# Second attention of a two-layer block: own weights for q, k, v and output, and 64x64 products four at a time

## Chip, cores and metric

The kernel is one program on the 8 cores of one Trainium2 chip. Each core works on 16 of the 128 sequences, and the cores exchange nothing. The time is the device time of the slowest core in microseconds (us). All matrix products are made by TensorE (PE in the profile). VectorE is DVE, ScalarE is ACT, GpSimd is POOL, and SyncE (SP) issues most of the transfers.

## The reference, cut to what matters

```python
for layer in (0, 1):                       # x, ctx: (128 sequences, 64 tokens, 128)
    x = x + tanh(g_xattn[layer]) * attention(layernorm(x), ctx, mask)
    x = x + tanh(g_ffn[layer]) * experts(layernorm(x))

# layer 0: 16 heads of 8, 32 experts of 64 and a shared one, 8 chosen per token
# layer 1, the attention that changes: 16 heads of 64
q = z @ Wq.T                               # Wq (1024, 128)
k, v = split(ctx @ Wkv.T)                  # Wkv (2048, 128)
o = softmax(q @ k.T / 8) @ v               # per head: 64 x 64 scores
y = o @ Wout.T + b_out                     # Wout (128, 1024)
# layer 1 experts: 8 of 512, 2 chosen per token
```

Everything is fp32. Where the kernel wants the speed of fp32r products it splits both factors into a high and a low part and adds three products (high by high, high by low, low by high).

## The kernel before, in words

A core's 1024 tokens are eight tiles of 128 tokens, or four pairs of tiles (`N = PAIRS = 4`, 256 tokens a pair). Four stages follow each other: `attention_0`, `experts_0`, `attention_1`, `experts_1`. Within a stage each engine has its own list of instructions in a fixed order written out by hand, and semaphores order the engines against each other.

`attention_0` is the first attention (plain fp32). Beside it the kernel makes absorbed weights for the second one. `make_mn` (L779, products on L786 and L787) forms for each of 16 heads M = Wq.T Wk and N = Wv.T Wout, 128x128 each, as fp32 products over 64 rows of the array; the Wq, Wk side lies on partitions 0 to 63 and the Wv, Wout side on 64 to 127. `mn_high` (ACT) and `mn_low` (DVE) take them out of PSUM and split them. GpSimd normalizes the probabilities (`normalize`, L471) and makes the low parts of the first experts' weights (`weights_low`, L476). TensorE puts its scores on L739, its weighted values on L765 (four products 32 columns wide, side by side in the array), its output placement on L775 (64 columns wide) and its transposes on L751.

`experts_0` ends with the first steps of the next stage: `next_g` (L917) makes g = M z for pair 0 in eight chunks of 512 columns, through `make_g` (L355, products L360 to L362) and `keep_g` (L365).

`attention_1`, for each pair: `score` (L1377) puts the mask into PSUM with an fp32r product (L1384) and adds ctx g, one full 128x128 fp32 load of g against 64 columns of ctx for each tile, sequence and pair of heads (L1390). `softmax_shift`, the exponential, `denominators` and GpSimd's `normalize` (L1180) follow, then `turn_probs` (transposes, L1398). `make_u` (L1371, products L1373 to L1375) multiplies ctx with the turned probabilities. `output` (L1402, products L1406 to L1408) multiplies 16 heads of N with u. Every result that enters a split product is copied by ACT (high part) and subtracted by DVE (low part, L1246). The lists FIRST, MIDDLE and LAST (L1093 to L1095) interleave the g chunks of the next pair with the u chunks of this one over four or five PSUM banks. GpSimd also loads and splits two chunks of the last stage's weights per pair (`load`, `split`, L1185 to L1193).

`experts_1` uses the split weights and reuses the buffer of g for the spread routing weights.

An fp32 matmul call is two MATMUL records and two weight loads in the trace; an fp32r call and a transpose are one of each.

Of the kernel before, what the change touches and what calls it, by code (L numbers as in the profile page):

```python
# [24 lines left out]
P = 128  # L25
# [11 lines left out]
HEADS = 16  # L37
MASKED = 2.0 ** 100
# [279 lines left out]
class FrontA:  # L318


    def __init__(self, nc, s, ctx):
# [6 lines left out]
        self.g_mm, self.g_ready = sem("g_mm"), sem("g_ready")  # L328
# [3 lines left out]
        self.g = ctx.enter_context(nc.sbuf_tensor("fa_g", [P, HEADS // 2, 4, 2, S], F32))  # L332
# [12 lines left out]
    def high_part(self, act, k, bank):  # L345
        act.wait_ge(self.zT_mm, k + 1)
        if k > 0:
            act.wait_ge(self.g_mm, 8 * k)
        act.activation(self.zT_hi[:, :], bank, ACT.Copy, bias=0.0).then_inc(self.zT_hi_ready, 1)
# [5 lines left out]
    def make_g(self, pe, c, bank):  # L355
        for half in range(2):
            h = 2 * c + half
            dst = bank[:, half * 2 * P:(half + 1) * 2 * P]
            m_hi, m_lo = self.s.m_hi[:, h * D:(h + 1) * D], self.s.m_lo[:, h * D:(h + 1) * D]
            pe.matmul(dst, m_hi, self.zT_hi[:, :], start=True, stop=False)  # L360
            pe.matmul(dst, m_hi, self.zT_lo[:, :], start=False, stop=False)
            last = pe.matmul(dst, m_lo, self.zT_hi[:, :], start=False, stop=True)  # L362
        last.then_inc(self.g_mm, 1)

    def keep_g(self, act, k, c, bank):  # L365
        act.wait_ge(self.g_mm, 8 * k + c + 1)
        act.activation(self.g[:, c, :, :, :].rearrange("p b h i -> p h b i"), bank.rearrange("p (h b i) -> p h b i", h=2, b=4),
                       ACT.Copy, bias=0.0).then_inc(self.g_ready, 1)


def attention_0(nc, s, a):
# [4 lines left out]
    with ExitStack() as ctx:  # L376
# [6 lines left out]
        def sem(name):  # L383
# [23 lines left out]
        loaded, loaded_too, mn_loaded, rest_loaded = sem("loaded"), sem("loaded_too"), sem("mn_loaded"), sem("rest_loaded")  # L407
        gates_loaded, ctx_loaded = sem("gates_loaded"), sem("ctx_loaded")
        zeroed, consts, gates = sem("zeroed"), sem("consts"), sem("gates")
        mn_mm, mn_hi_ready, mn_ready = sem("mn_mm"), sem("mn_hi_ready"), sem("mn_ready")  # L410
# [11 lines left out]
        wq1, wk1, wv1, wo1 = [s.fa.g[rows, at:at + 4, :, :, :].rearrange("p a b h i -> p (a b h i)").rearrange("p (h d) -> p h d", d=D)  # L422
                              for rows in (slice(0, 64), slice(64, P)) for at in (0, 4)]
# [9 lines left out]
        mn_in = [(wq1, a["wq1"]), (wk1, a["wk1"]), (wv1, a["wv1"]), (wo1, a["wo1"])]  # L433
        mn_banks = [turned[:, 0, :], turned[:, 1, :], late[:, :]]

        def product_mn(c):

            at = HEADS * D * (c % 2) + 4 * D * (c // 2)
            return mn_banks[c % 3], s.mn_hi[:, at:at + 4 * D], s.mn_lo[:, at:at + 4 * D]
# [6 lines left out]
        def _(sp):  # L446
# [6 lines left out]
            for dst, src in mn_in:  # L453
                sp.dma_start(dst, src).then_inc(mn_loaded, 16)
# [4 lines left out]
            sp.dma_start(s.ctx[:, :, :], a["ctx"]).then_inc(ctx_loaded, 16)  # L459
# [3 lines left out]
            sp.wait_ge(ctx_loaded, 16)  # L463

        @block.gpsimd
        def _(pool):
# [10 lines left out]

            def constants():
# [9 lines left out]
            pool.memset(s.c_hi[:, :, :, :].bitcast(F32), 0.0)  # L488
            pool.memset(s.c_lo[:, :, :, :].bitcast(F32), 0.0)
# [3 lines left out]
            pool.drain()  # L493
            constants()
            for i in range(N):
                normalize(i)
                weights_low(i)
            weights_low(N)

        @block.vector  # L500
        def _(dve):
# [33 lines left out]
            def mn_low(k):  # L535
                product, hi, lo = product_mn(k)
                dve.wait_ge(mn_hi_ready, k + 1)
                dve.tensor_tensor(lo, product, hi.bitcast(F32), ALU.subtract).then_inc(mn_ready, 1)

# [1269 lines left out]
```

## Time and profile before

| | us |
|---|---|
| median of three runs | 421.25 (420.5 to 422.6) |
| profiled execution, its own time | 417.96 |
| its span, slowest core (core 1) | 416.2 |
| fastest core | 405.4 |
| TensorE busy, core 1 | 365.7 (88% of the span) |
| TensorE weight loads | 302.9 (73%) |
| VectorE busy | 293.3 (70%) |
| ScalarE busy | 231.0 (56%) |
| GpSimd busy | 127.1 (31%) |

A busy TensorE is not one at its peak, as its records overlap: what one record costs in a row of them is the distance from one start to the next. In the rows below a timeline line is: start, duration, engine, source line, operation, destination and sources by the program's names, shape, and the number of records merged into the line; in brackets the idle time before it and what ended that. The page's clock row is the granted TensorE clock, 1.00 for 2.4 GHz and 0.50 for 1.2 GHz.

### The profile page before, as it was taken

The numbers are of one execution on the slowest core, as the hardware profiler recorded it, in microseconds if no ns is written. First come the engines' busy times: TensorE is split into PE (matmuls) and PEld (weight loads), VectorE is DVE, ScalarE is ACT, GpSimd is POOL, SyncE is SP. The second block draws the span as 40 slices with busy tenths as digits, with TensorE's granted clock in tenths as the row PEclk, the third lists the DMA queues.
The fourth block names the chain that finished last, engine by engine and source line by source line (L and its number), as shares of the span: only waits on it lengthen the run. The fifth ranks groups of instructions, "written<-read, shape, count | busy, mean of one in ns | idle before, by whom it ended". The sixth has DMA issues, their size and how long they took to land. (4 is left out here: it accounts for less than half of the span.)

```text
span 416.2 us, 6059 instructions; the slowest of 8 cores (405.4 to 416.2 us)
## 1 busy us (share of the span) xinstructions
PE 365.7 (88%) x2122; PEld 302.9 (73%) x2122; DVE 293.3 (70%) x601; ACT 231.0 (56%) x396; POOL 127.1 (31%) x99
## 2 busy tenths in 40 slices
PE   2657889659998999999889999989989989999995
PEld 1445667537786777777779989979967868888883
DVE  3449478896858758636876758764795969777776
ACT  2563876633564554553572663821257857777771
POOL 3026164351544654431162922711530000000000
PEclk9988898886999999999999999965899989999999
DMA  5950122000000000003011020110001400141000
GB/s 158 206 181 14 52 65 63 2 2 0 0 2 2 2 0 0 2 0 102 0 52 50 9 94 2 52 50 0 2 0 57 148 1 2 48 139 43 1 2 25
DMA packets 7454, 16.97 MB, mean 41 GB/s; under 512 B 2032, under 2 KB 2672, under 8 KB 7168
## 3 DMA queue, kind: packets, MB, share of 16 engines
q1 hardware_dynamic: 5840, 12.32, 10.2%
q0 software_dynamic: 1152, 4.19, 3.2%
q8 instruction: 17, 0.28, 0.3%
q10 hardware_dynamic: 432, 0.07, 0.1%
q14 instruction: 13, 0.11, 0.1%
HBM read 16.03 MB, written 0.56 MB: 40 GB/s over the span
## 5 line engine op out<-in xcount | busy, mean ns | idle before, releaser
L963 POOL TENSOR_TENSOR e_hidden_lo<-e_hidden,e_hidden_hi 128x512 fp32r<-128x512 f32 x32 | 41.6, 1301 | 56.8 <-ACT e_hidden_hi L976 56.5
L1601 ACT ACTIVATE e_active<-e_up,b_sb 128x512 f32<-128x512 f32 x64 | 43.9, 690 | 20.8 <-PE e_up L1566 18.5
L1632 DVE TENSOR_TENSOR e_hidden_lo<-e_active,e_hidden_hi 128x512 fp32r<-128x512 f32 x64 | 43.8, 690 | 15.5 <-ACT e_hidden_hi L1592 13.6
L1043 DVE TENSOR_TENSOR e_raised<-e_up,e_gated 128x512 f32<-128x512 f32 (+1 forms) x34 | 23.4, 689 | 26.0 <-PE e_up L889 19.6
L1390 PEld LDWEIGHTS a_scores<-ctxT_sb,fa_g 128*128 128x128 f32 x256 | 37.9, 227 | 0.9
L1390 PE MATMUL a_scores<-ctxT_sb,fa_g 128*128 128x64 f32 x256 | 36.8, 307 | 0.0
L986 ACT ACTIVATE e_gated<-e_gate 128x512 f32<-128x512 f32 (+1 forms) x34 | 20.2, 594 | 25.4 <-PE e_gate L889 25.4
L1180 POOL TENSOR_TENSOR a_probs<-a_probs,a_rden 128x512 f32<-128x512 f32 x16 | 17.2, 1097 | 54.9 <-DVE a_rden L1237 54.9
L976 ACT ACTIVATE e_hidden_hi<-e_hidden 128x512 fp32r<-128x512 f32 x34 | 21.3, 628 | 19.8 <-DVE e_hidden L1025 19.6
L1592 ACT ACTIVATE e_hidden_hi<-e_active 128x512 fp32r<-128x512 f32 x48 | 30.0, 626 | 0.0
L1340 ACT ACTIVATE a_probs<-a_probs 128x1024 f32<-128x1024 f32 x8 | 8.5, 1058 | 34.0 <-DVE a_probs L1230 34.0
L1564 PE MATMUL e_up<-zT_hi,w_hi 128*128 128x512 f32 x64 | 26.0, 406 | 1.0 <-PEq L1120 1.0
L1565 PE MATMUL e_up<-zT_lo,w_hi 128*128 128x512 f32 x64 | 25.4, 397 | 0.0
L1566 PE MATMUL e_up<-zT_hi,w_lo 128*128 128x512 f32 x64 | 25.2, 395 | 0.0
L471 POOL TENSOR_TENSOR a_probs<-a_probs,a_rden 128x1024 f32<-128x1024 f32 x8 | 15.2, 1901 | 32.5 <-DVE a_rden L525 32.5
L739 PE MATMUL a_scores<-a_kz,a_qm 128*128 128x256 f32 x64 | 21.1, 487 | 3.2 <-ACT a_qm L617 3.2
L1025 DVE TENSOR_TENSOR e_hidden<-e_spread,e_raised 128x512 f32<-128x512 f32 x32 | 21.8, 680 | 0.0
L1228 DVE TENSOR_REDUCE a_top<-a_scores 128x16 f32<-128x1024 f32 x8 | 9.7, 1217 | 15.2 <-PE a_scores L1390 15.2
L739 PEld LDWEIGHTS a_scores<-a_kz,a_qm 128*128 128x128 f32 x64 | 15.0, 247 | 6.6 <-ACT a_qm L617 3.9
L1406 PE MATMUL late<-a_u_hi,mn_hi 128*128 128x256 f32 x64 | 19.2, 300 | 0.0
L1407 PE MATMUL late<-a_u_lo,mn_hi 128*128 128x256 f32 x64 | 18.8, 294 | 0.0
L887 PE MATMUL e_gate<-zT_hi,w_hi 128*128 128x512 f32 (+1 forms) x34 | 14.7, 431 | 4.7 <-PEq L376 4.7
(285 smaller groups left out, 1073.0 us busy)
## 6 DMA issues: line engine op xcount, KB each, us to landing
a_staging<-in_w_moe POOLq DMA_DIRECT2D x8, 512.0 KB, 3.9
fa_g<-f_rows SPq DMA_DIRECT2D x16, 256.0 KB, 4.9
a_staging<-in_w_moe SPq DMA_DIRECT2D x5, 640.0 KB, 4.1
fa_g<-in_wq SPq DMA_DIRECT2D x1, 512.0 KB, 10.1
fa_g<-in_wk SPq DMA_DIRECT2D x1, 512.0 KB, 11.8
fa_g<-in_wv SPq DMA_DIRECT2D x1, 512.0 KB, 13.4
fa_g<-in_wo SPq DMA_DIRECT2D x1, 512.0 KB, 15.3
ctx_sb<-in_ctx SPq DMA_DIRECT2D x1, 512.0 KB, 11.0
```

Of the source, the lines that this page charges most:

```text
L739: last = pe.matmul(scores[:, t, half, :, b, :], q, kz[:, 2 * t + b, :, :], start=True, stop=True)
L963: pool.tensor_tensor(hidden_lo[:, g % RING, :], hidden[:, g % RING, :], hidden_hi[:, g % RING, :].bitcast(F32), ALU.subtract).then_inc(hid ...
L976: act.activation(hidden_hi[:, g % RING, :], hidden[:, g % RING, :], ACT.Copy, bias=0.0).then_inc(hidden_hi_ready, 1)
L1025: dve.tensor_tensor(hidden[:, g % RING, :], spread[:, j % 2, :], raised[:, g % 2, :], ALU.mult).then_inc(hidden_ready, 1)
L1043: dve.tensor_tensor(raised[0:m, g % 2, :], up[0:m, g % 2, :], gated[0:m, g % 2, :], ALU.mult).then_inc(raised_ready, 1)
L1390: last = pe.matmul(scores[:, t, r, b, :], fa.g[:, r, 2 * t + b, :, :].rearrange("p h i -> p (h i)"), s.ctxT[:, at:at + S], start=False, st ...
L1564: pe.matmul(up[:, q % 4, :], w_hi, z_hi, start=True, stop=False)
L1565: pe.matmul(up[:, q % 4, :], w_hi, z_lo, start=False, stop=False)
L1566: pe.matmul(up[:, q % 4, :], w_lo, z_hi, start=False, stop=True).then_inc(up_mm, 1)
L1592: act.activation(hidden_hi[:, g % RING, :], active[:, g % 4, :], ACT.Copy, bias=0.0).then_inc(hi_ready, 1)
L1601: act.activation(active[:, q % 4, :], up[:, q % 4, :], ACT.Gelu, bias=s.b1[:, q:q + 1]).then_inc(active_ready, 1)
L1632: dve.tensor_tensor(lo, active[:, g % 4, :], hi.bitcast(F32), ALU.subtract).then_inc(lo_ready, 1)
```

## The change

The absorbed weights are gone. `Wq`, `Wkv` and `Wout` come in as one array of 4096 columns (`w_attn`), and GpSimd splits it into `attn_hi` and `attn_lo` during `attention_0` (`attention_parts`, four chunks of 1024 columns), together with high and low parts of the transposed context (`context_parts`). The second attention then makes q, keys and values for each pair with split fp32r products (24 records of 256 columns for q, 24 for the keys, 12 of 512 columns for the values). Scores are 64x64x64 fp32 products per head: the head's place in a pair of heads picks the rows of the array and the PSUM bank, the other index picks the columns, so that four neighbours use the four 64x64 quarters. The weighted values are made in the same way. Probabilities are no longer split, and the output product runs over 8 pairs of heads instead of 16 heads.

Number of TensorE records for a pair in the middle, before and after: scores 64 and 128 (plus 4 for the mask in both), g 48 and q 24, keys 0 and 24, values 0 and 12 (512 columns), u 24 (512 columns) and weighted values 128, output 48 and 24, transposes of probabilities 16 in both.

Core of the diff:

```diff
@@ attention_0, sync queue
-            for dst, src in mn_in:
-                sp.dma_start(dst, src).then_inc(mn_loaded, 16)
+            for k in range(2):
+                sp.dma_start(attn_staging[:, k, :], a["w_attn"][:, k * 1024:(k + 1) * 1024]).then_inc(attn_loaded[k], 16)
...
-            sp.dma_start(s.ctx[:, :, :], a["ctx"]).then_inc(ctx_loaded, 16)
+            for k in range(2, 4):
+                sp.wait_ge(attn_split, k - 1)
+                sp.dma_start(attn_staging[:, k % 2, :], a["w_attn"][:, k * 1024:(k + 1) * 1024]).then_inc(attn_loaded[k % 2], 16)
@@ attention_0, GpSimd
+            def context_parts():
+                pool.wait_ge(loaded, FIRST)
+                pool.wait_ge(loaded_too, 16 * len(then))
+                pool.tensor_copy(s.cT_hi[:, :], s.ctxT[:, :])
+                pool.drain()
+                pool.tensor_tensor(s.cT_lo[:, :], s.ctxT[:, :], s.cT_hi[:, :].bitcast(F32), ALU.subtract)
+
+            def attention_parts(k):
...
+                pool.tensor_copy(s.attn_hi[:, c], attn_staging[:, k % 2, :])
+                pool.drain()
+                pool.tensor_tensor(s.attn_lo[:, c], attn_staging[:, k % 2, :], s.attn_hi[:, c].bitcast(F32),
+                                   ALU.subtract).then_inc(attn_split, 1)
...
+            context_parts()
             constants()
+            attention_parts(0)
             for i in range(N):
                 normalize(i)
                 weights_low(i)
+                if i < N - 1:
+                    attention_parts(i + 1)
             weights_low(N)
@@ attention_0, TensorE: make_mn(0) to make_mn(3) and their waits are gone, with mn_high and mn_low
-                    pe.wait_ge(mn_loaded, 16 * len(mn_in))
-                    make_mn(0)
                     pe.wait_ge(loaded_too, 16 * len(then))
                 if i + 1 < N:
                     project_qk(i + 1)
-                if i == 0:
-                    make_mn(1)
@@ attention_1, GpSimd
-                for k in range(2 * i, 2 * i + 2):
+                for k in ((0, 1), (2, 3, 4), (5, 6, 7), ())[i]:
                     split(k)
@@ attention_1, TensorE
             def score(i, t):
                 if i > 0:
-                    pe.wait_ge(pT_ready, 4 * i - 1 + t)
+                    pe.wait_ge(o_ready, 4 * i - 2 + 2 * t)
...
+                for c in range(4):
+                    for b in range(2):
+                        tokens = slice(t * P + b * S, t * P + b * S + S)
+                        for p in range(2):
+                            for h in range(2):
+                                rows = slice(64 * h, 64 * h + 64)
+                                last = pe.matmul(scores[64 * p:64 * p + 64, t, h, c * P + b * S:c * P + b * S + S],
+                                                 fa.q[rows, 2 * c + p, tokens], keys[rows, 2 * c + p, tokens],
+                                                 start=False, stop=True, skip_group_check=True)
...
+            def weigh_values(i, t):
+                pe.wait_ge(v_ready, 4 * i + 2 * t + 2)
+                pe.wait_ge(pT_ready, 4 * i + 2 * t + 2)
...
+                                last = pe.matmul(scores[64 * h:64 * h + 64, t, b, pr * S:pr * S + S],
+                                                 values[rows, t, pr * P + h * S:pr * P + h * S + S],
+                                                 pT[rows, t, h, pr * S:pr * S + S], start=True, stop=True)
...
+            for kind, _, c in ORDER[0:8]:
+                if kind == "k":
+                    make_keys(0, c)
+                else:
+                    make_values(0, c)
...
             for i in range(N):
+                pe.wait_ge(fa.q_ready, 4 * i + 4)
+                pe.wait_ge(k_ready, 4 * i + 4)
                 score(i, 0)
...
                 score(i, 1)
                 if 0 < i < N - 1:
                     pe.wait_ge(fa.zT_ready, i + 2)
                 if i > 0:
+                    output(i - 1)
                 if last:
+                    for c in range(V_LATE, 4):
+                        make_values(i, c)
+                    turn_y(i - 1)
                     f1.logits(pe, 0, for_experts)
+                else:
+                    for c in range(4):
+                        make_q(i + 1, c)
+                    if i > 0:
+                        turn_y(i - 1)
+                    for c in range(4):
+                        make_keys(i + 1, c)
+                turn_probs(i, 0)
+                turn_probs(i, 1)
+                weigh_values(i, 0)
+                if not last:
+                    make_values(i + 1, 0)
+                    make_values(i + 1, 1)
+                weigh_values(i, 1)
+                if i < N - 2:
+                    make_values(i + 1, 2)
+                    make_values(i + 1, 3)
+            pe.wait_ge(x_new, N - 1)
+            output(N - 1)
```

q, keys and values share three PSUM banks in turn (`bank_free` waits for the copy of the chunk three before). ACT copies q and keys and turned probabilities, DVE copies values; weighted values are copied high by ACT and low by DVE. In `experts_0` four q chunks (`next_q`) stand where eight g chunks were. In `experts_1` the spread routing weights get a buffer of their own.

## Rows read from the trace of the kernel before

**Rows 1.** Cores view, the whole program: span, mean granted TensorE clock.
```profile
core 0: 406.4 us, clock 0.963
core 1: 416.2 us, clock 0.936
```

**Rows 2.** Busy time by stretch, core 0: us, then each engine, then PEclk.
```profile
192.30:218.30 26.00, 23.11 (x160) 20.30 (x161) 19.01 (x43) 14.78 (x25) 10.41 (x10) 1.00 0.14 44
218.30:246.00 27.70, 27.43 (x209) 25.62 (x207) 19.90 (x30) 15.18 (x28) 14.87 (x12) 1.00 0.18 56
246.00:275.90 29.90, 27.83 (x209) 25.74 (x209) 22.39 (x42) 15.34 (x27) 12.88 (x11) 1.00 0.15 42
275.90:305.70 29.80, 29.00 (x218) 26.73 (x218) 24.97 (x48) 12.12 (x22) 11.35 (x8) 1.00 0.03 13
```

**Rows 3.** Timeline, TensorE of core 0, second pair: start us, duration us.
```profile
218.33 0.40 PE L1384 MATMUL a_scores<-mask_add,pick 128*128 128x512 f32 x1
218.57 1.89 PE L1390 MATMUL a_scores<-ctxT_sb,fa_g 128*128 128x64 f32 x16
220.27 0.48 PE L1384 MATMUL a_scores<-mask_add,pick 128*128 128x512 f32 x1
...
226.69 0.28 PE L1407 MATMUL late<-a_u_lo,mn_hi 128*128 128x256 f32 x1
226.81 0.28 PE L1408 MATMUL late<-a_u_hi,mn_lo 128*128 128x256 f32 x1
```

**Rows 4.** Timeline, TensorE of core 0, first attention: products on parts of the array.
```profile
28.57 0.27 PE L786 MATMUL late<-fa_g 64*128 64x128 f32 x1
28.58 0.27 PE L787 MATMUL a_turned<-fa_g 64*128 64x128 f32 x1
28.68 0.27 PE L786 MATMUL late<-fa_g 64*128 64x128 f32 x1
...
56.81 0.97 PE L775 MATMUL late<-a_v_in,a_heads 128*64 128x64 f32 x16
57.70 2.00 PE L739 MATMUL a_scores<-a_kz,a_qm 128*128 128x256 f32 x8
...
60.49 0.64 PE L765 MATMUL late<-a_probsT,a_vz 128*32 128x128 f32 x16
61.07 1.09 PE L751 MATMUL a_turned<-ident_sb,a_probs 128*128 128x128 f32 x8
```

**Rows 5.** Timeline, TensorE of core 0, first attention: the two waits around the weight products.
```profile
24.48 0.37 PE L786 MATMUL a_turned<-fa_g 64*128 64x128 f32 x1 [2.27 <-DMA fa_g<-in_wo]
...
26.29 1.22 PE L725 MATMUL a_early<-ctxT_sb,a_qk_in 128*128 128x256 f32 x2
...
40.78 0.37 PE L786 MATMUL a_turned<-fa_g 64*128 64x128 f32 x1
...
44.91 1.67 PE L751 MATMUL a_turned<-ident_sb,a_probs 128*128 128x128 f32 x8 [2.96 <-DVE mn_lo L538]
```

**Rows 6.** Timeline, VectorE of core 0, second pair.
```profile
222.58 1.22 DVE L1228 TENSOR_REDUCE a_top<-a_scores 128x16 f32<-128x1024 f32 x1 [2.22 <-PE a_scores L1390]
...
238.20 0.69 DVE L1246 TENSOR_TENSOR a_u_lo<-a_work,a_u_hi 128x512 fp32r<-128x512 f32 x1 [0.18 <-ACT a_u_hi L1309]
```

**Rows 7.** Timeline, GpSimd of core 0, second pair.
```profile
230.85 4.42 POOL L1180 TENSOR_TENSOR a_probs<-a_probs,a_rden 128x512 f32<-128x512 f32 x4 [7.12 <-DVE a_rden L1237]
235.22 1.03 POOL L1191 CAST w_hi<-a_staging 128x1024 fp32r<-128x1024 f32 x1
236.47 2.41 POOL L1193 TENSOR_TENSOR w_lo<-a_staging,w_hi 128x1024 fp32r<-128x1024 f32 x1 [0.22 <-issue]
```

**Rows 8.** Timeline, TensorE of core 1, last pair.
```profile
274.72 3.51 PE L1390 MATMUL a_scores<-ctxT_sb,fa_g 128*128 128x64 f32 x16
```

**Rows 9.** Windows view of core 1, columns as in rows 2.
```profile
280.00:290.00 10.00, 10.00 (x47) 9.81 (x47) 3.92 (x4) 2.03 (x3) 2.04 (x2) 0.50 0.00 0
```

**Rows 10.** Line view of core 0: durations ns min/median/max, first and last start.
```profile
L181 DVE TENSOR_TENSOR larger<-f_groups x2: 591/1834/3078, 85.8 to 123.7; 128x256 f32<-128x256 f32 x2
```

More of the change, by code:

```diff
@@ L1119, in attention_1 @@
     SCALE = 64.0 ** -0.5
+    ORDER = chunks(N - 1)
     with ExitStack() as ctx:
@@ new lines, in make_keys @@
+            def make_keys(i, c):
+                bank_free(("k", i, c))
+                bank = bank_of(("k", i, c))
+                c_hi, c_lo = s.cT_hi[:, 2 * P * i:2 * P * i + 2 * P], s.cT_lo[:, 2 * P * i:2 * P * i + 2 * P]
+                for half in range(2):
+                    w_hi, w_lo = weights(WK + (2 * c + half) * P, P)
+                    dst = bank[:, half * 2 * P:(half + 1) * 2 * P]
+                    pe.matmul(dst, w_hi, c_hi, start=True, stop=False)
+                    pe.matmul(dst, w_hi, c_lo, start=False, stop=False)
+                    last = pe.matmul(dst, w_lo, c_hi, start=False, stop=True)
+                last.then_inc(k_mm, 1)
@@ L1396, in turn_probs @@
                     pe.wait_ge(normed, 4 * i + 2 * t + half + 1)
-                    for pr in range(4 * half, 4 * half + 4):
-                        last = pe.transpose(scores[:, t, pr, :, :].rearrange("p b j -> p (b j)"), probs[:, t, pr * P:(pr + 1) * P],
-                                            s.ident[:, :])
+                    for c in range(4):
+                        at = half * 512 + c * P
+                        last = pe.transpose(scores[:, t, half, c * P:(c + 1) * P], probs[:, t, at:at + P], s.ident[:, :])
@@ L1409, in output @@
+            def output(k):
+                pe.wait_ge(o_ready, 4 * k + 4)
+                for pr in range(8):
+                    w_hi, w_lo = weights(WO + pr * P, P)
+                    pe.matmul(out_sum, w_hi, o_hi[:, pr, :], start=(pr == 0), stop=False)
+                    pe.matmul(out_sum, w_hi, o_lo[:, pr, :], start=False, stop=False)
+                    last = pe.matmul(out_sum, w_lo, o_hi[:, pr, :], start=False, stop=(pr == 7))
                 last.then_inc(out_mm, 1)
@@ L1482, in _ @@
-            output(N - 1, 1)
+                else:
+                    for c in range(4):
+                        make_q(i + 1, c)
+                    if i > 0:
+                        turn_y(i - 1)
+                    for c in range(4):
+                        make_keys(i + 1, c)
+                turn_probs(i, 0)
+                turn_probs(i, 1)
+                weigh_values(i, 0)
+                if not last:
+                    make_values(i + 1, 0)
+                    make_values(i + 1, 1)
```

466 lines of the change are left out of this document (171 added, 295 removed).

## The prediction

> **What bounds the kernel now.** I read the cores view first. The span of a core is 406 us for most and 416.2 for the slowest, and the slowest sets the time [rows 1]. Then I read the busy time by stretch for the second attention, one stretch for each of its four pairs: 26.0, 27.7, 29.9 and 29.8 us, together 113.4, with TensorE busy 23.1, 27.4, 27.8 and 29.0 and no other engine above 25.0 [rows 2]. So from the second pair on this stage is TensorE's list of instructions, end to end, and an edit there is worth what it takes off that list, until the softmax chain beside it is late.
>
> A record's price is the distance between two starts. A 256-column split product costs 0.12 us (226.69 to 226.81), a 512-column one 0.24 (218.33 to 218.57), and half a score step with its mask 1.94 (218.33 to 220.27), which leaves 1.70 for 16 records, 0.106 each [rows 3]. As a check, a pair before the change: four halves 7.8, g 48 x 0.12 = 5.8, u 24 x 0.24 = 5.8, output 48 x 0.12 = 5.8, transposes 16 x 0.11 = 1.8. That is 27.0, against 27.7 measured [rows 2].
>
> In the first attention I looked for what waits for the weight products. TensorE stands 2.27 us for the last of their four transfers, and makes the first group until 26.29. Later it starts the fourth group at 40.78 and can only transpose at 44.91, as VectorE still makes low parts [rows 5].
>
> **The unknown price: a 64x64 record.** The trace has no product on a quarter of the array. The nearest rows are these. Two products on the two row halves start 0.01 us apart, and the next one 0.10 to 0.11 later, so row halves run at the same time, weight load included (28.57 to 28.68) [rows 4]. Four 32-column products side by side take 0.58 us for 16 records (60.49 to 61.07), 0.036 each, the change of array shape after them included. Products 64 columns wide that mostly follow each other on one half take 0.89 for 16, 0.056 each (56.81 to 57.70) [rows 4]. If all four quarters keep the 0.056 pace, a record costs 0.056 / 4 = 0.014. If the four-wide case is the floor it costs 0.036, and if the quarters take turns 0.056. I take 0.025, the middle of the first two: both directions of sharing are shown singly, and 0.014 would ask TensorE to take instructions faster than any row here does. For the range I keep 0.014 and 0.036, and 0.056 is a rival.
>
> The Trainium skill bears on this place: "TensorE: Matmul & The Clock Gate", section "Wait — 56ns, not 53.3ns?", says starts never come closer than about 25 ns however small the product. By that rule 0.014 would be out and 0.025 the best price, so the sum would stay and its low end would rise by some 8 us. The two starts 0.01 us apart speak against it for products on different parts of the array.
>
> **Second attention, a middle pair.** Masks 4 x 0.24 = 1.0. Scores 128 x 0.025 = 3.2. q 24 x 0.12 = 2.9, keys 2.9, values 12 x 0.24 = 2.9, output 2.9. Transposes 1.8. Weighted values 128 x 0.025 = 3.2. Changes of array shape: the 0.58 us of the four-wide group exceed four groups at 0.11 by 0.14, and four changes make 0.6. Transposes of z and y 0.5. Sum 21.9, say 22.0. Waits I put at 1.0: the softmax chain must fit beside it. From the second score step's end that chain is two VectorE passes of 1.2 (the shift and the top, 1.22 each), the exponential, the sum, and GpSimd's four products in 4.42 [rows 6, 7], some 8.9 us in all. TensorE covers it with output, q and keys, 8.7 us. ACT's copies of q and keys are as long as the chunks that they follow and keep pace. So a middle pair takes 23.0: the second pair gains 27.7 - 23.0 = 4.7. The third makes two value chunks less (1.4) and takes 21.6, a gain of 29.9 - 21.6 = 8.3.
>
> **First pair.** It now begins with eight chunks of keys and values (8 x 0.72 = 5.8, and 0.5 for the experts' transposes) and two score steps of 2.1, to 10.5. There is no output to hide the softmax, so VectorE's chain ends at 16.4, GpSimd at 19.3, transposes at 19.7, and weighted values with four value chunks at 26.0. Before it took 26.0 [rows 2]: no gain. The shorter q in `experts_0` gives 24 records less, 2.9 us, on a TensorE that is busy throughout there.
>
> **Last pair.** Output, two late value chunks and the router cover less than the softmax: GpSimd is through at 14.4, transposes at 14.8, weighted values at 18.2. Then come the high and the low copy (0.69 for one low part [rows 6]) behind the router's ranking on VectorE, 20.8, and output 2.9. That is 23.7, and with 1.2 for late normalization 24.9: a gain of 29.8 - 24.9 = 4.9. The stage gains 0 + 4.7 + 8.3 + 4.9 = 17.9.
>
> **First attention.** Removed: the wait for the transfer 2.27, the first group 1.81 (24.48 to 26.29), the third group 1.8 like it, the fourth with its wait 4.13 (40.78 to 44.91) [rows 5]; the second group lay under a wait for ACT. Sum 10.0. Added: GpSimd gets five times a copy and a subtraction of 1024 columns, 1.03 and 2.41 with a gap, 3.7 us [rows 7], 18 in all. They stand in its queue ahead of `normalize`, for which `turn` waits. In steady state they fit in the idle time between two normalizations with under 1 us to spare. On the SP queue the chunks 2 and 3 stand ahead of the experts' third chunk, which has some 15 us. VectorE also suffers: one comparison of 256 elements took 3.08 us while GpSimd subtracted, and 0.59 another time [rows 10]. I take 2.0 off, with bounds of 0 and 6: gain 8.0.
>
> The skill's "SBUF — State Buffer", section "SBUF: two separate sides", says that VectorE and GpSimd lock a shared pair of ports for a whole instruction and the loser fully blocks. By it each of the ten added instructions can cost VectorE up to its 2.4 us, where the sum charges 2.0 in all. The comparison's 3.08 against 0.59 agrees with it.
>
> **Sum on an undisturbed core:** 17.9 + 2.9 + 8.0 = 28.8, so 406.4 becomes 377.6.
>
> **The slowest core.** Core 1 loses 9.8 us against core 0. Its clock was at half in the last pair's scores: 3.51 us for 16 records against 1.89 [rows 3, 8], four times, 6.5 us. TensorE was busy without a break there and the clock still stayed at half [rows 9]. The new scores are 1.6 us instead of 3.4 and dense products follow them, so such a stretch should be shorter. But there are more waits in the first and last pair that can bring it about. I put the slowest core's loss at 5, with bounds of 0 and 9.8: 382.6 against 416.2, 33.6 less. The profiled execution's own 417.96 becomes 384.4. The median of the three runs is 421.25, 3.3 above the profiled one, and I predict from the median: 421.25 - 33.6 = 387.7, or 388.
>
> **Rivals.**
> (A) The forecast, 388. At 0.014 for a record: 0.011 x (512 weighted values + 256 of the 512 score records, the others lie beside VectorE) = 8 less. With no GpSimd cost 2 less and no clock loss 5 less: 374. At 0.036, 0.011 x 900 = 10 more, with the first attention giving only 4: 402.
> (B) Softmax and GpSimd become the bound instead of TensorE. A middle pair has 0.2 us less cover than chain, and GpSimd now splits three chunks in pairs 1 and 2, some 15 to 18 us with its transfers, ahead of the next normalization. If every pair is 2.5 us late: 388 + 10 = 398. For it: the waits of the first pair, where TensorE was busy only 23.1 of 26.0 [rows 2]. Against: GpSimd was idle 7.12 us before its normalization [rows 7].
> (C) The quarters take turns: 0.056 instead of 0.025 on some 940 records, 29 more: 417, 1% faster than before. Against it stand both concurrent rows [rows 4].
> (D) Slower: the clock. Small products on quarters may leave it at half, as it stayed in core 1's scores [rows 9]. At half clock TensorE's work grows by 3.51 / 1.89 = 1.86. The four pairs hold some 82 us of it, so 70 more for the whole stage. From 383, which has no clock loss, the gain of 38 is gone once 54% of the stage runs at half. At 80% it is 439. Against it: the dense products between, 11.6 us a pair.
> That the absorbed weights go and yet the work stays is no case here: the counts of records follow from the code.
>
> **How the numbers follow.** Chances: A 0.60, B 0.20, C 0.12, D 0.08. A and B with their bounds give the range 374 to 407, and leave C and D out. Some 0.5% is what a measurement of this kernel can tell from no change. A, B and half of C, which lies close to that bound, are faster: 0.87. The rest of C is partly the same, 0.05, and partly slower with D: 0.08.
>
> **What would show it.** Score steps: with the mask, 64 records in 1.6 us (0.9 for 0.014, 2.3 for 0.036, 3.6 for C). Weighted values the same. Pairs of about 26, 23, 21.6 and 25 us in the busy time by stretch. The first e_up of the last stage near 278 on an undisturbed core, the first e_gate near 89. B shows as TensorE idle before the transposes, ended by GpSimd. D shows in the clock row of the second attention. A clock near 1.00 with scores at 3.6 us would make me wrong by C, and a first attention no shorter than before by GpSimd's added work.

## The result, and the profile after

The changed kernel takes 386.7 us (median of 4 runs, 385.6 to 388.2) against 421.35 for the kernel before in the same session (420.5 to 422.6): ratio 0.918, 95% interval 0.914 to 0.922. The profiled execution took 388.21. In some runs of these kernels single cores, or all of one die, lose their clock for 10 us or more, as core 1 in [rows 1], and a time below is that of the runs where none did, unless said otherwise. The kernel before takes 410.3 to 412.4 us where none does, so 24 to 26 of the 34.6 us gained, some 6%, do not hang on such a loss.

The cores view and the page after (spans of all eight 378.8 to 386.3):

```profile
core 0: 384.2 us, clock 0.931
...
core 3: 386.3 us, clock 0.925
...
core 6: 378.8 us, clock 0.948
```

```profile
PE 327.3 (85%) x2682; PEld 262.5 (68%) x2682; DVE 285.5 (74%) x569; ACT 214.5 (56%) x364; POOL 141.7 (37%) x107
```

Core 0 went from 406.4 to 384.2, the slowest core from 416.2 to 386.3 [rows 1]. TensorE's busy share fell from 88% to 85%, GpSimd's rose from 31% to 37%. The busy time by stretch of core 0, cut as in [rows 2] (us, then each engine, then PEclk):

```profile
178.90:207.40 28.50, 23.54 (x376) 19.68 (x377) 22.36 (x40) 14.87 (x24) 12.38 (x11) 1.00 0.18 57
207.40:229.20 21.80, 21.12 (x365) 18.77 (x365) 14.59 (x23) 11.80 (x20) 10.17 (x11) 0.92 0.16 50
229.20:253.50 24.30, 18.20 (x359) 16.27 (x357) 21.85 (x41) 11.89 (x20) 17.97 (x14) 0.97 0.22 67
253.50:283.00 29.50, 23.07 (x345) 19.67 (x345) 20.83 (x35) 9.76 (x17) 7.72 (x7) 0.73 0.00 1
```

The four pairs take 28.5, 21.8, 24.3 and 29.5 us. In the first, third and last TensorE is busy 23.5 of 28.5, 18.2 of 24.3 and 23.1 of 29.5. The end of the last stretch is the first e_up at 283.0; measured to that point, before's last pair is 30.8 (306.7 less 275.9). The boundaries of the stages on core 0, first before and then after (TensorE timeline: start, duration):

```profile
97.01 0.77 PE L887 MATMUL e_gate<-zT_hi,w_hi 128*128 128x512 f32 x1 [4.59 <-PEq L376]
...
306.68 0.47 PE L1564 MATMUL e_up<-zT_hi,w_hi 128*128 128x512 f32 x1 [0.97 <-PEq L1120]
```

```profile
85.66 0.76 PE L841 MATMUL e_gate<-zT_hi,w_hi 128*128 128x512 f32 x1 [4.78 <-PEq L376]
...
178.94 0.36 PE L1298 MATMUL a_work<-cT_hi,attn_hi 128*128 128x256 f32 x1 [0.32 <-PEq L803]
...
282.99 0.47 PE L1511 MATMUL e_up<-zT_hi,w_hi 128*128 128x512 f32 x1 [0.32 <-PEq L1060]
```

Second attention began at 192.3 before [rows 2]. The table puts this beside the forecast:

| core 0, us | before | after | change | forecast |
|---|---|---|---|---|
| first attention, to the first e_gate | 97.0 | 85.7 | -11.4 | -8.0 |
| experts_0 with the next q | 95.3 | 93.3 | -2.0 | -2.9 |
| second attention, to the first e_up | 114.4 | 104.0 | -10.3 | -17.9 |
| experts_1 | 99.7 | 101.2 | +1.5 | 0 |
| what the slowest core adds | 9.8 | 2.1 | -7.7 | -4.8 |
| span of the slowest core | 416.2 | 386.3 | -29.9 | -33.6 |

Core 0 reached its first e_gate later than most before, and in the change its own clock holds it up, as shown below. By the median of the eight cores the first e_gate moves from 95.6 to 84.9 (-10.7) and the span from 407.0 to 382.6 (-24.4), and what the slowest core adds to the median goes from 9.2 to 3.7.

A score step is one tile's 64 records behind its two mask products. The steps after (TensorE timeline of core 0):

```profile
207.43 0.79 PE L1321 MATMUL a_scores<-mask_add,pick 128*128 128x512 f32 x2 [0.92 <-DVE a_o_lo L1169]
208.15 1.99 PE L1331 MATMUL a_scores<-a_keys,fa_q 64*64 64x64 f32 x64
...
211.59 1.16 PE L1331 MATMUL a_scores<-a_keys,fa_q 64*64 64x64 f32 x64
...
253.54 1.19 PE L1321 MATMUL a_scores<-mask_add,pick 128*128 128x512 f32 x2 [4.21 <-DVE a_o_lo L1169]
254.67 1.99 PE L1331 MATMUL a_scores<-a_keys,fa_q 64*64 64x64 f32 x64
```

At full clock 64 records take 1.16 us with the last one's length, and their starts lie 0.015 us apart: the first to the last is 0.94 us. At half clock the same step takes 1.99. And TensorE stands 4.21 us ahead of the last pair's first mask until VectorE's low half (`a_o_lo`) is there. What VectorE and GpSimd did in such a wait, at the end of pair 0 (VectorE timeline, then GpSimd's):

```profile
197.49 0.91 DVE L71 TENSOR_SCALAR ln_mean<-ln_mean 128x4 f32<-128x4 f32 x1
198.32 0.15 DVE L72 TENSOR_TENSOR ln_rstd<-ln_rstd 128x4 f32<-128x4 f32 x1
...
198.88 2.24 DVE L92 TENSOR_SCALAR ln_rstd<-ln_var 128x4 int32<-128x4 int32 x1
...
201.67 1.39 DVE L102 TENSOR_TENSOR ln_step<-ln_step,ln_var 128x4 f32<-128x4 f32 x1
```

```profile
197.34 1.03 POOL L1124 CAST w_hi<-a_staging 128x1024 fp32r<-128x1024 f32 x1
198.70 2.39 POOL L1126 TENSOR_TENSOR w_lo<-a_staging,w_hi 128x1024 fp32r<-128x1024 f32 x1 [0.32 <-issue]
...
201.98 1.05 POOL L1124 CAST w_hi<-a_staging 128x1024 fp32r<-128x1024 f32 x1
```

These VectorE operations have four columns: they are the variances and the reciprocal square roots of the next layer normalization, eighteen in a row, called root operations below. One takes 0.15 us when alone. L71 ends at 198.4 (197.49 + 0.91), with GpSimd's copy (197.34 + 1.03), L92 ends at 201.1, with GpSimd's subtraction (198.70 + 2.39), and L102 ends at 203.1, with the next copy (201.98 + 1.05). Behind them stand the value copies and low halves that TensorE needs.

### The profile page after: what moved, and what is told of

The parts are those of the page before. It is cut to its first block and busy times, and to the rows that moved or that the text cites. A ratio compares the mean times of both kernels' runs of the same rounds, so it can differ in the third digit from the quotient of the medians.

```text
span 386.3 us, 7104 instructions; the slowest of 8 cores (378.8 to 386.3 us)
## 1 busy us (share of the span) xinstructions
PE 327.3 (85%) x2682; PEld 262.5 (68%) x2682; DVE 285.5 (74%) x569; ACT 214.5 (56%) x364; POOL 141.7 (37%) x107
## 3 DMA queue, kind: packets, MB, share of 16 engines
q1 hardware_dynamic: 5952, 11.80, 10.3%
## 5 line engine op out<-in xcount | busy, mean ns | idle before, releaser
L938 ACT ACTIVATE e_gated<-e_gate 128x512 f32<-128x512 f32 (+1 forms) x34 | 20.2, 595 | 24.6 <-PE e_gate L843 24.5
L1110 POOL TENSOR_TENSOR a_probs<-a_probs,a_rden 128x512 f32<-128x512 f32 x16 | 16.4, 1048 | 32.0 <-DVE a_rden L1164 32.0
L975 DVE TENSOR_TENSOR e_hidden<-e_spread,e_raised 128x512 f32<-128x512 f32 x32 | 21.8, 680 | 0.0
L1141 DVE COPY a_values<-a_work 128x512 f32<-128x512 f32 x16 | 10.7, 681 | 11.4 <-PE a_work L1311 11.3
L717 PEld LDWEIGHTS a_scores<-a_kz,a_qm 128*128 128x128 f32 x64 | 14.6, 239 | 6.4 <-ACT a_qm L612 3.9
L1126 POOL TENSOR_TENSOR w_lo<-a_staging,w_hi 128x1024 fp32r<-128x1024 f32 x6 | 14.2, 2371 | 8.4 <-issue 8.4
L468 POOL TENSOR_TENSOR w_lo<-a_staging,w_hi 128x1280 fp32r<-128x1280 f32 x5 | 14.6, 2935 | 0.0
L1331 PEld LDWEIGHTS a_scores<-a_keys,fa_q 64*64 64x64 f32 x512 | 11.6, 182 | 4.3 <-issue 4.3
L1511 PEld LDWEIGHTS e_up<-zT_hi,w_hi 128*128 128x128 f32 x64 | 12.1, 190 | 3.6 <-issue 0.6
```

The lines of the kernel that those rows point to most:

```text
L717: last = pe.matmul(scores[:, t, half, :, b, :], q, kz[:, 2 * t + b, :, :], start=True, stop=True)
L938: act.activation(gated[0:m, g % 2, :], gate[0:m, g % 2, :], ACT.Silu, bias=0.0).then_inc(gated_ready, 1)
L975: dve.tensor_tensor(hidden[:, g % RING, :], spread[:, j % 2, :], raised[:, g % 2, :], ALU.mult).then_inc(hidden_ready, 1)
L1511: pe.matmul(up[:, q % 4, :], w_hi, z_hi, start=True, stop=False)
```

## The experiments

The first theory: the second attention falls short of the forecast because VectorE's root operations wait for GpSimd's splits, TensorE then idles, and its clock falls behind the idle time. Its rivals: the records are dearer than they look, VectorE is late by its own work, or GpSimd's queue is. Unless said otherwise a time below compares with 386.7.

**Which quarters run together.** Two kernels change only the order of the products.

```diff
-for c in range(4):
-    for b in range(2):
-        for p in range(2):
-            for h in range(2):
+for p in range(2):
+    for h in range(2):
+        for c in range(4):
+            for b in range(2):
```

> The changed kernel (386.7 us) with only the order of the 64x64 products turned round: all 16 products of one quarter of the array, then the 16 of the next, in scores and in weighted values. Same products, same results. Theory (the four quarters run at once, which is why 64 records take 0.94 us): neighbours now share a quarter, so each of the 64 records of a step costs what the kernel before showed for one on a part of the array, 0.056 us; a step takes 3.6 us in place of 0.94, and 16 steps add up to 43 us: 420 to 430 us. Rival (64x64 records simply follow each other at 0.015 us, whichever part they use): a step stays at 0.94 us and the time at 387 us. Between them (only the two column halves or only the two row halves overlap): 1.8 us a step, 400 us.

In the second, neighbours share 64 rows and alternate on the column halves:

```diff
+for h in range(2):
+    for c in range(4):
+        for b in range(2):
+            for p in range(2):
```

> The changed kernel (386.7 us) with the order of the 64x64 products turned so that neighbours use the same 64 rows of the array and take turns on its two column halves; the two row halves no longer alternate. Same products. In the order of the change 64 records take 0.94 us from the first start to the last (0.015 us each), quarter by quarter 3.18 us (0.050). Theory (two quarters in a row overlap whichever they are): 0.025 us a record, 1.6 us a step, 16 steps of 0.65 us more, of which pairs 0 and 2 hide some: 392 to 396 us. Rival (quarters overlap only if their rows differ): 0.050 us a record and about 402 us, as quarter by quarter. Rival (they overlap if their columns differ): 0.015 us and 387 us.

Score steps of both, and of a third kernel that makes each step of weighted values twice (128 records):

```profile
212.05 3.40 PE L1331 MATMUL a_scores<-a_keys,fa_q 64*64 64x64 f32 x64
```

```profile
184.64 1.91 PE L1331 MATMUL a_scores<-a_keys,fa_q 64*64 64x64 f32 x64
```

```profile
195.32 2.10 PE L1353 MATMUL a_scores<-a_pT,a_values 64*64 64x64 f32 x128
```

```diff
-                for c in range(4):
+                for c in [0, 1, 2, 3] * 2:
```

> The changed kernel (386.7 us) with each step of weighted values made twice over (128 records in place of 64, same results), 8 steps. Theory (a record costs 0.015 us and the step is on the path): 0.94 us more for each of 8 steps, 7.5 us in all, 394 us; where a wait for VectorE follows the step (pairs 0 and 2) part of it is hidden, 391 us at the least. Rival (the forecast's 0.025 us a record): 12.8 us, 399.5 us. Rival (TensorE's steps are hidden behind GpSimd and VectorE throughout): 387 us.

Quarter by quarter 64 records take 3.40 us (0.050 apart), with two quarters alternating 1.91 (0.027), with four 1.16 (0.015). A quarter is busy for about 0.05 to 0.06 us per record, as the 0.056 in [rows 4], and the four work at once. The whole kernels take 401.8 us (one run of five; the expectation of 420 to 430 failed), 393.35 and 390.7. That is less than the steps grow: 16 steps by 2.24 us are 36, of which 15 are seen, and 16 by 0.75 are 12, of which 6.7 are seen. For 8 doubled steps by 0.94 it is 4.0 of 7.5. The rate is settled. Where the rest went is not the same in each. In core 0's second attention TensorE is idle for 18.0 us in the change, for 5.2 quarter by quarter and for 18.7 with the doubled steps, and the mean granted clock of the stage is 0.90, 0.99 and 0.97. So quarter by quarter the longer steps fill idle stretches and the clock is higher; with the doubled steps the idle time stays as it was, and what hides the rest is the higher clock alone. With two quarters in turn it is the other way on six of the eight cores: their second pair runs at a clock of 0.77 to 0.81 and takes 27.1 to 28.4 us, where the two with full clock take 23.1.

**GpSimd's splits.** First nearly left out:

```diff
-pool.tensor_copy(hi, staging[:, k % 2, :])
+pool.tensor_copy(hi[:, 0:1], staging[:, k % 2, 0:1])
...
-pool.tensor_tensor(lo, staging[:, k % 2, :], hi.bitcast(F32), ALU.subtract).then_inc(w_split, 1)
+pool.tensor_tensor(lo[:, 0:1], staging[:, k % 2, 0:1], hi[:, 0:1].bitcast(F32), ALU.subtract).then_inc(w_split, 1)
```

> The changed kernel (386.7 us) with the eight splits of w_moe1 on GpSimd in the second attention cut from 1024 columns to one, so most of the expert weights of the last stage are not made; the DMAs and all waits stay. Theory (small VectorE operations of the normalization's roots wait until GpSimd's copy or subtraction of 1024 columns is through, which makes the values and the low halves late at the ends of pairs 0 and 2, and TensorE idle there for 4.7 and 4.2 us, with its clock at half behind each): those VectorE operations fall back to 0.16 us each, both idle stretches nearly vanish, and with the clock 10 to 14 us go: 373 to 377 us. Rival (VectorE is late by the amount and the place of its own work, not by GpSimd's): the operations keep their length and the time stays within 2 us of 386.7. Rival (GpSimd's own queue holds up the normalization of the probabilities, and so the transposes): the gain is at the first transposes of each pair, about 1 us a pair, 383 us.

Most of the last stage's split weights are then not made. It took 373.4 us, 13.3 less. One of the root operations in a line view (durations ns min/median/max), in the change and then in this kernel, and the latter's stretches:

```profile
L92 DVE TENSOR_SCALAR ln_rstd<-ln_var x6: 160/167/2236, 64.0 to 289.4; 128x4 int32<-128x4 int32 x6
```

```profile
L92 DVE TENSOR_SCALAR ln_rstd<-ln_var x6: 158/166/171, 64.1 to 277.3; 128x4 int32<-128x4 int32 x6
```

```profile
179.00:203.50 24.50, 23.19 (x376) 19.76 (x377) 18.35 (x40) 14.87 (x24) 6.66 (x11) 1.00 0.21 66
203.50:225.10 21.60, 19.77 (x365) 17.64 (x365) 14.48 (x23) 11.79 (x20) 6.70 (x12) 1.00 0.24 66
225.10:246.10 21.00, 18.22 (x359) 16.29 (x358) 17.04 (x41) 11.59 (x20) 6.43 (x13) 1.00 0.21 62
246.10:270.90 24.80, 18.81 (x344) 16.13 (x345) 18.76 (x35) 10.06 (x18) 4.23 (x4) 0.93 0.01 1
```

Beyond 0.16 us each, the four-column operations of core 0's second attention last 11.2 us in all in the change and 2.2 here, and what is left is two of 1.0 us and one of 0.7. The pairs take 24.5, 21.6, 21.0 and 24.8 us, 91.9 in all against 104.1. GpSimd's splits cost 12 us of the second attention.

Then the root operations moved behind what TensorE needs:

```diff
                 if i == 0:
                     s.ln.statistics(dve, 4, 4)
-                    s.ln.variance(dve, 4, 4)
-                    s.ln.scale(dve, 4, 4)
...
                     output_low(i, 1, 1)
+                    if i in (0, N - 2):
+                        s.ln.variance(dve, 4 if i == 0 else 0, 4)
+                        s.ln.scale(dve, 4 if i == 0 else 0, 4)
```

> The changed kernel (386.7 us) with the variances and roots of the normalization (VectorE, pairs 0 and 2) moved behind the copies of the values and the low halves of the output. All else is kept. Theory (they stand ahead of what TensorE waits for at the end of pairs 0 and 2): idle stretches of 4.7 and 4.2 us shrink to about 1 us each and the half clock behind them goes too: 376 to 380 us. Rival (the wait only moves: the next normalized tiles come some 5 us later and TensorE waits for their transpose instead, in pair 1 and in the last pair): 384 to 388 us.

```profile
202.56 1.16 PE L1329 MATMUL a_scores<-a_keys,fa_q 64*64 64x64 f32 x64
210.61 0.66 PE L343 MATMUL late<-ident_sb,fa_z 128*128 128x128 f32 x2 [6.89 <-DVE fa_z L114]
...
263.44 1.08 PE L145 MATMUL a_work<-ident_sb,z 128*128 128x128 f32 x4 [9.29 <-DVE z L114]
```

391.6 and 392.5 us (two runs of four): 5 slower, outside both expectations. The first score steps now start without a long wait, but TensorE stands 6.89 and 9.29 us for the next normalized tiles. The rival's mechanism was right and I had set its price too low: what stands last is the chain of the eighteen small operations, 5.8 us long in pair 0 with a single one blocked (for 2.28).

Then the same splits in other places:

```diff
+def splits(chunks):
+    for k in chunks:
+        split(k)
+        if k + 2 < 8:
+            load(k + 2)
 for i in range(N):
-    normalize(i)
-    for k in ((0, 1), (2, 3, 4), (5, 6, 7), ())[i]:
-        split(k)
-        if k + 2 < 8:
-            load(k + 2)
+    if i > 0:
+        pool.wait_ge(shifted, 2 * i + 1)
+    splits(((0, 1), (2,), (5,), (7,))[i])
+    normalize(i)
+    splits(((), (3, 4), (6,), ())[i])
```

> The changed kernel (386.7 us) with the same eight splits on GpSimd in other places: chunks 0 and 1 ahead of the normalization of pair 0's probabilities, 2, 5 and 7 ahead of those of pairs 1, 2 and 3 (each behind the first subtraction of the pair's largest scores), 3 and 4 behind pair 1's, and only 6 behind pair 2's. Nothing is left out. Theory (where the splits are left to one column the time is 373.4 us, and what they cost is that VectorE's root operations wait for them): few of them now meet the roots, so 8 to 12 us go: 375 to 379 us. Rival (the splits cost by their amount, wherever they stand, since they then hold up the normalization of the probabilities): 384 to 389 us.

It took 381.5, 5 less, short of what I expected. In pair 0 a root operation now met GpSimd's normalization (VectorE, then GpSimd):

```profile
192.81 4.05 DVE L67 TENSOR_TENSOR ln_mean<-ln_stats 128x4 f32<-128x4 f32 x1
```

```profile
192.80 4.04 POOL L1110 TENSOR_TENSOR a_probs<-a_probs,a_rden 128x512 f32<-128x512 f32 x4
```

It waited from the first to the end of the fourth of GpSimd's products, 4.05 us, and one such operation did so on each of the eight cores here and in the next kernel (3.8 to 4.5 us). So it is not the splits alone that block, but the normalization too. With the last pair's ranking of experts also moved behind the first low halves, and ScalarE's tanh behind the high ones:

```diff
                     f1.count_before(dve)
-                    f1.choose_two(dve)
                     output_low(i, 0, 0)
                     output_low(i, 0, 1)
-                    f1.weigh_two(dve, 0)
+                    f1.choose_two(dve)
```

> The kernel with the early splits, and in the last pair the low halves of the output's first half placed ahead of the choice of the two experts on VectorE, and the tanh behind the output's high halves on ScalarE. Theory (VectorE is free for the low halves 1.3 us late in the last pair, because the ranking of experts stands ahead of them): 1.3 us less than with the early splits alone, 374 to 378 us. Rival (the last pair ends by the last record of weighted values, 1.3 us behind the others, and by the expert weights that the next stage needs): no difference, or up to 1 us more.

381.2 us, no difference that can be told. The last version lets chunks 1 and 6 wait until the roots are through:

```diff
-    splits(((0, 1), (2,), (5,), (7,))[i])
+    splits(((0,), (2,), (5,), (7,))[i])
     normalize(i)
-    splits(((), (3, 4), (6,), ())[i])
+    if i in (0, N - 2):
+        pool.wait_ge(v_ready, 4 * i + 5)
+    splits(((1,), (3, 4), (6,), ())[i])
```

> As the kernel with the early splits (381.5 us), but chunk 1 and chunk 6 wait until VectorE has copied the first values of the next pair, so that they stand behind the root operations of pairs 0 and 2. Theory (what is left over the 373.4 us of the one-column splits is the root operations that still wait for GpSimd, 4.7 us of them in pair 2, and in pair 0 the normalization of the probabilities that waits for chunk 1): each pair regains 1.5 to 2.5 us, 377 to 379 us. Rival (the rest is in the places where the splits now hold up the normalization, pairs 1 and 3, which stay): 381 us.

375.5 us, 11.2 less than the change with not a column of work left out, and better than expected. The added length of the four-column operations is 2.7 us.

**The clock.** 32 products into an unread place fill the wait at the end of pair 2:

```diff
+if i == N - 2:
+    pe.wait_ge(x_new, i)
+    for _ in range(32):
+        pe.matmul(out_sum, weights(WO, P)[0], s.cT_hi[:, 0:2 * P], start=True, stop=True)
```

> The changed kernel (386.7 us) with TensorE given 32 products of 128x256, whose result nobody reads, at the end of pair 2, where it idles 4.2 us and its granted clock falls to half for 11 us from 251 us on. Theory (the clock falls because of the idle stretch): the engine stays at full clock, and the steps of the last pair that ran at half (two score steps at 1.99 us in place of 1.16, masks, transposes, the start of the output product) take 3 to 4 us less: 383 us. Rival (the clock falls anyway, for another reason than the idle time): 386.7 us. Rival (the added products run over into the waiting scores): up to 2 us more, 389 us.

Stretches of the change, then of this kernel:

```profile
250.00:254.00 4.00, 0.46 (x1) 0.48 (x2) 3.70 (x10) 0.49 (x1) 2.69 (x2) 0.78 0.01 5
254.00:258.00 4.00, 2.77 (x67) 1.96 (x67) 4.00 (x6) 0.00 (x0) 2.99 (x2) 0.50 0.00 0
258.00:262.00 4.00, 4.00 (x71) 3.23 (x72) 2.21 (x3) 1.79 (x3) 0.00 (x0) 0.50 0.01 4
```

```profile
250.00:254.00 4.00, 3.51 (x58) 2.97 (x60) 3.93 (x8) 0.00 (x0) 3.11 (x2) 1.00 0.01 2
254.00:258.00 4.00, 1.31 (x48) 1.14 (x38) 4.00 (x5) 0.00 (x0) 2.64 (x2) 1.00 0.02 4
258.00:262.00 4.00, 4.00 (x88) 3.62 (x87) 3.81 (x4) 2.03 (x3) 0.00 (x0) 1.00 0.02 4
```

The clock stays at 1.00 where it was at 0.50, and on all eight cores the last pair's first score step takes 1.16 us where it took 1.76 to 1.99. But that gives only 1.5 us on core 0's last pair (27.9 from the first mask to the first e_up, against 29.4) and nothing that can be told in the time (386.2). The clock falls again later. Six of the eight cores have it low by the second score step, and cores 0 and 6, which do not, differ in the output product (both behind an idle stretch of 3.70 us), core 0 first:

```profile
274.00:278.00 4.00, 3.08 (x14) 3.11 (x15) 0.77 (x2) 1.02 (x2) 0.00 (x0) 0.50 0.00 0
```

```profile
274.00:278.00 4.00, 3.54 (x26) 3.35 (x27) 0.00 (x0) 0.71 (x3) 0.00 (x0) 1.00 0.00 0
```

From the product's first record to the first e_up core 0 takes 5.8 us and core 6 3.4, and core 6's last pair is 25.2 us, the others' 27.6 to 29.0. So the second fall, ahead of the output product, costs 2.4 us. The same filling there, on top of the best version:

```diff
+for _ in range(24):
+    pe.matmul(out_sum, weights(WO, P)[0], s.cT_hi[:, 0:2 * P], start=True, stop=True)
 output(N - 1)
```

> As the kernel with chunks 1 and 6 behind the roots, with 24 products of 128x256 that nobody reads on TensorE in the idle stretch (3.7 us) ahead of the last pair's output product. Theory (the idle stretch is what lets the clock fall; the filled wait of pair 2 kept it at 1.00): the 24 records of the output product take 2.9 us in place of 5.1, 2 us less than without them, 375 to 377 us. Rival (the chain runs through VectorE's low halves and the added products are late by as much as they give): no difference.

The output product and the second 20 us of the next stage, first without the filling, then with it:

```profile
265.32 0.55 PE L1370 MATMUL late<-a_o_hi,attn_hi 128*128 128x256 f32 x1 [2.25 <-DVE a_o_lo L1177]
...
271.10 0.47 PE L1519 MATMUL e_up<-zT_hi,w_hi 128*128 128x512 f32 x1 [0.32 <-PEq L1060]
...
291.10:311.10 20.00, 18.39 (x77) 14.59 (x76) 16.25 (x34) 12.33 (x23) 0.00 (x0) 0.91 0.00 0
```

```profile
264.60 3.40 PE L1438 MATMUL late<-cT_hi,attn_hi 128*128 128x256 f32 x24
267.84 0.28 PE L1370 MATMUL late<-a_o_hi,attn_hi 128*128 128x256 f32 x1
...
271.12 0.47 PE L1521 MATMUL e_up<-zT_hi,w_hi 128*128 128x512 f32 x1 [0.32 <-PEq L1060]
...
291.10:311.10 20.00, 18.39 (x86) 14.56 (x85) 17.31 (x36) 13.37 (x24) 0.00 (x0) 1.00 0.00 0
```

373.2 us, 2.4 less. On core 0 the 24 output records end as late as before (270.8 on both, in a stage that began 1.1 us later), so the filling gives 1 us there. Core 0 is the one whose score steps still meet a low clock. On the other seven the last pair runs at 1.00 throughout and takes 23.9 to 24.2 us, against 23.8 to 26.2 without the filling. By the median of the cores the last pair gives 1.3 us and the next stage 1.0. In the stretch shown the clock dips on five of eight cores without the filling (0.83 to 0.91) and on one with it; from one profiled execution of each, that the filling does this is not shown, and why the clock dips 20 us into the next stage stays open.

**The first attention.** The kernel before without its absorbed weights (`mn_high`, `mn_low` and the waits go with the products, and their places are set to zero):

```diff
+            pool.memset(s.mn_hi[:, :].bitcast(F32), 0.0)
+            pool.memset(s.mn_lo[:, :].bitcast(F32), 0.0)
...
-                else:
-                    pe.wait_ge(mn_ready, 8)
...
-                    pe.wait_ge(mn_loaded, 16 * len(mn_in))
-                    make_mn(0)
```

> The kernel before (421 us) with the absorbed weights not made: in the first attention the 32 weight products of TensorE, their copies by ScalarE and VectorE and the two waits on them are left out, and the places of the products hold zeros; the second attention runs as before on those zeros. It measures what the change takes out of the first attention by itself, with none of the context and weight splits that it gives GpSimd there. Theory (the forecast's sum: 2.27 + 1.81 + 1.8 + 4.13 us of waits and products): 10.0 us less, 411 us. The two traces differ by 13.4 us at the start of the second attention, of which the forecast gives 2.9 to the shorter q: if the 10.5 us left are what removal gives after the splits have cost 2 us, this run shows 12.5 us less, 409 us. Rival (loading of the inputs holds up the first attention anyway): 4 us less, 417 us.

```profile
86.78 0.77 PE L860 MATMUL e_gate<-zT_hi,w_hi 128*128 128x512 f32 x1 [5.31 <-PEq L376]
```

The first e_gate starts at 86.8 us on core 1 and at the median of the cores, against 95.6 before, 8.8 earlier. The time is 412.1, as in every run some cores lost their clock for 10 us; undisturbed cores took 397.2 to 399.4. But the stage did not start as before. The two added fills of 4096 columns stand on GpSimd at its start, and VectorE's first normalization waits for them (core 1: GpSimd, VectorE, TensorE):

```profile
4.51 3.52 POOL L493 MEMSET mn_hi<- 128x4096 f32 x1
7.96 3.52 POOL L494 MEMSET mn_lo<- 128x4096 f32 x1
```

```profile
4.51 7.00 DVE L70 TENSOR_SCALAR ln_mean<-ln_mean 128x2 f32<-128x2 f32 x1
```

```profile
18.56 3.78 PE L720 MATMUL a_scores<-a_kz,a_qm 128*128 128x256 f32 x8 [3.17 <-ACT a_qm L610]
```

The first scores start at 18.6 us on all eight cores, where they start at 12.3 to 15.4 before and 12.4 to 14.6 in the change. So this run holds up its own gain by 5 us. From the first scores to the first e_gate (median of the cores) it is 82.3 us before, 68.2 here and 71.6 in the change: 14.0 for what was removed, and 3.4 back for what the change adds. Both may be somewhat large, as the transfers had 5 us more of a lead here.

## Why the prediction held, and where its steps did not

The total (388, measured 386.7) came out from errors of both signs, and that it lies so near is luck. On core 0 the first attention gave 3.4 us more than forecast and the slowest core 2.9 more, while the second attention gave 7.6 less, `experts_1` 1.5 less and `experts_0` 0.9 less: the span fell by 29.9 and not by 33.6. The median of the runs fell by 34.6, as the profiled execution of the change was the slowest of its four and that of the kernel before lay 3.3 under its median. The low end of the range does not add up either: 388 less 8, 2 and 5 is 373, not 374.

- **The record.** I took 0.025 us and it is 0.015 at full clock: the low end, 0.056 / 4, was right, since the four quarters overlap almost wholly (0.050, 0.027, 0.015 with one, two and four). Some records start 0.007 us apart. Over the 940 records that the forecast counts, the price was some 9.4 us too high, and this hid as much of the waits that it left out. The Trainium skill's rule that starts never come closer than 25 ns ("TensorE: Matmul & The Clock Gate", section "Wait — 56ns, not 53.3ns?") would have made a step 1.6 us by an estimate, and the measurement decides against it for products on different quarters. The Trainium skill's "TensorEngine Tiling (Array Packing)", section "Key Properties", says that tiles load weights and multiply independently of each other; the three orders agree.
- **First attention.** 8.0 forecast (10.0 removed, 2.0 added), 10.7 measured at the median of the cores. Both terms were too small: counted from the first scores, what was removed gave 14.0 and what was added cost 3.4. One of the ways in which it costs shows on core 1, where two operations of a normalization (128x128 each) last 2.67 us from 13.84, where they last 0.60 before, and GpSimd's `cT_lo` stands beside them (2.33 from 13.84).
- **Second pair.** 23.0 forecast, 21.8 measured. With the record at 0.015 the forecast would have been 20.4, so its other terms were 1.4 too low here.
- **First, third and last pair.** 26.0, 21.6 and 24.9 forecast; 28.5, 24.3 and 29.5 measured (the last to the first e_up, where it was 30.8 before). The step "waits I put at 1.0" failed: I priced the lock of VectorE's and GpSimd's ports in the first attention and left it out in the second, where eighteen small operations of the normalization stand ahead of what TensorE needs. With the splits gone these pairs take 24.5, 21.0 and 24.8, with them moved behind the roots 24.5, 21.6 and 26.2. Rival B had the size right for the first and third (2.5 us a pair) and the place wrong: TensorE waits for VectorE's low halves, not for GpSimd ahead of the transposes. The Trainium skill's "SBUF — State Buffer", section "SBUF: two separate sides", says that the pair of ports is locked for a whole instruction and the loser fully blocks. The ends at 198.4, 201.1 and 203.1 agree; the 4.05 us show that the loser can sit out four of the winner's instructions.
- **The clock.** Rival D did not come, but a piece of its mechanism did: score steps of 1.99 us at half clock on all cores, behind the two new idle stretches. A filled wait removes the first of those in the last pair on every core, and the second on two of the eight.
- **The slowest core.** I left it 5 us of its 9.8 and it kept 2.1. In none of the change's four runs did a core lose 10 us. This is a large part of the gain: 7.7 of 29.9. That shorter steps do it, as the forecast argued, no run isolates, but one points that way: quarter by quarter, with steps of 3.40 us, the loss is back on single cores in three of five runs. In the profiled one core 5 has its last two score steps at 5.99 us and a last pair of 37.9, the others 30.0 to 32.5.

## What to carry to other kernels

Price small products by the part of the array that they occupy, and order them so that neighbours use different parts. The order alone was worth 7 us here with two parts in turn and 15 with one, part of it through the clock. When TensorE's work shrinks, look through VectorE's list for chains of tiny operations ahead of what it must deliver, and at what GpSimd does meanwhile: the same eight splits cost 13 us or 2 by where they stand. Moving the chain behind the delivery only moved the wait; moving GpSimd's work was the cure. And read where a kernel with something left out starts its work before trusting its gain: two fills of memory, put in for the missing products, delayed the first attention by 5 us.

## What the runs showed of the hardware that I had not expected

- Four-column VectorE operations of 0.16 us lasted up to 2.4 us, always to the end of a GpSimd instruction (within 0.12 us in every trace here), and up to 4.5 us across four of GpSimd's products in a row. A two-column one lasted 7.00 us, across two fills.
- 64x64 fp32 records of four quarters start 0.007 us apart within a group and 0.015 on average, their weight loads included.
- The last of the last pair's 128 weighted-value records started 0.9 to 1.6 us behind the others on all eight cores of the change, with no wait of its own that the profile shows. It did not on any core quarter by quarter or with the filled wait of pair 2, and on some cores of other variants. Its cause wasn't tried and stays open.
